# Graph network on one core: seven buffers for x W, stores first, last products on GpSimd

**Trace summary.** How to read it: one execution, slowest core, us unless ns; L and a number is a source line. 1 busy time by engine, 2 the same in 40 slices (tenths; PEclk the granted TensorE clock), 3 DMA queues, 4 the chain that set the end, 5 groups by cost and what they waited for, 6 DMA issues and landing times.

```text
span 3276.7 us, 35389 instructions
## 1 busy us (share of the span) xinstructions
PE 2323.7 (71%) x13074; PEld 1461.7 (45%) x13074; DVE 1558.1 (48%) x2581; ACT 497.5 (15%) x798; POOL 1636.4 (50%) x1757
## 2 busy tenths in 40 slices
PE   3565666666665666676656567667667989999996
PEld 2343444444443444444434344444444544455553
DVE  2554555455554555555555555555554531222115
ACT  1011111111111111111111111111111221111113
POOL 5565666666665666666666656666664110002211
PEclk6566666666666667667677676867777999999998
DMA  6232232323333343433344344444435988876661
GB/s 204 57 87 81 85 96 80 106 84 100 100 105 89 102 121 98 118 104 109 111 136 117 101 116 121 135 121 134 136 113 122 248 294 301 294 269 243 250 241 40
DMA packets 456700, 456.22 MB, mean 139 GB/s; under 512 B 163573, under 2 KB 402250, under 8 KB 456522
## 3 DMA queue, kind: packets, MB, share of 16 engines
q1 hardware_dynamic: 237358, 281.24, 25.8%
q0 software_dynamic: 52832, 109.16, 12.5%
q10 hardware_dynamic: 166332, 63.48, 8.0%
HBM read 368.61 MB, written 85.13 MB: 138 GB/s over the span
## 4 chain that ended last, share of the span: by engine, by line
another core or an unknown queue 40%; PE 37%; issue 8%; ACT 7%; DVE 3%; POOL 3%; DMA 2%; SPq 0%; ACTq 0%; DVEq 0%; POOLq 0%
PE pb L1504 8%; PE pb L1505 8%; ACT tmp L1631 6%; PE pb L1373 5%; PE pb L1400 4%; PE pb L1363 4%; POOL big L721 3%; PE pb L1379 2%; PE pb L1321 2%; PE pb L1432 2%; PE pb L1522 1%; DMA big<-at 1%; DVE big L831 0%; DVE big L833 0%
## 5 line engine op out<-in xcount | busy, mean ns | idle before, releaser
L721 POOL DMA_INDIRECT big<-xw,big x1612 | 1522.9, 945 | 959.9 <-issue 577.4
L905 DVE TENSOR_TENSOR big<-pb,big 128x512 f32<-128x512 f32 x404 | 260.0, 685 | 1037.3 <-remote 628.2
L1400 PEld LDWEIGHTS pb<-big 128*128 128x128 f32 x3232 | 545.3, 257 | 373.8 <-issue 354.4
L1373 PE MATMUL pb<-big 128*128 128x98 f16 x3136 | 269.0, 245 | 618.9 <-ACT tmp L1631 527.3
L1400 PE MATMUL pb<-big 128*128 128x64 f32 x3232 | 585.3, 346 | 147.3 <-issue 137.9
L1631 ACT CAST tmp<-pb 128x784 f16<-128x784 f32 x392 | 318.3, 812 | 2023.1 <-remote 1570.2
L1373 PEld LDWEIGHTS pb<-big 128*128 128x128 f16 x3136 | 228.0, 122 | 696.2 <-issue 392.7
L831 DVE TENSOR_TENSOR big<-pb,big 128x2048 f16<-128x2048 f32 x196 | 447.4, 2283 | 0.8
L1321 PE MATMUL pb<-big 64*128 64x512 f32 x808 | 318.2, 874 | 108.4 <-DVE big L905 89.5
L833 DVE TENSOR_TENSOR big<-pb,big 128x1568 f16<-128x1568 f32 x196 | 348.7, 1779 | 0.0
L1379 PE MATMUL pb<-tmp,ident 128*128 128x392 f16 x784 | 237.2, 443 | 0.0
(11 more groups left out here) (230 smaller groups left out, 1598.2 us busy)
## 6 DMA issues: line engine op xcount, KB each, us to landing
at<-tmp SPq DMA_DIRECT2D x196, 392.0 KB
big<-at SPq DMA_DIRECT2D x24, 3200.0 KB, 10.8
big<-at SPq DMA_DIRECT2D x24, 3072.0 KB, 19.8
big<-at ACTq DMA_DIRECT2D x32, 896.0 KB
big<-xw,big POOLq DMA_INDIRECT x1612
big<-in_ea SPq DMA_DIRECT2D x202, 64.0 KB
big<-at SPq DMA_DIRECT2D x13, 896.0 KB
big<-at ACTq DMA_DIRECT2D x24, 336.0 KB
```

The costliest lines, as they stand in the source:

```text
L721: nc.gpsimd.indirect_dma_start(gath[:, T8 * (n % NG) + t % T8, :], None, xw_d, bass.IndirectOffsetOnAxis(ap=src_i[:, t:t + 1], axis=0)).th ...
L905: nc.vector.tensor_tensor(msg[:, T8 * (n % 2) + 4 * q:T8 * (n % 2) + 4 * q + 4, :], PB[:, q, :].rearrange("p (t f) -> p t f", f=D), gath[: ...
L1373: last = nc.tensor.matmul(PB[:, 4 + g, i * KW:i * KW + KW], hot_lo[:, at_pair, :], hot_key[:, at_pair, :], start=True, stop=True)
L1400: last = nc.tensor.matmul(PB[:, 2 + n % 2, 0:WIN], msg[:, T8 * (n % 2) + t, :], hot_win[:, T8 * (n % 2) + t, :], start=(t == 0), stop=(t = ...
```

**Timings so far.**

| what | before |
|---|---|
| three runs, us | 3285.05, 3293.5, 3304.88; median 3293.5 |
| profiled execution: time / span, us | 3278.54 / 3276.7 |
| mean granted TensorE clock | 0.752 of full speed |
| PE / DVE / ACT / POOL busy, us | 2323.7 / 1558.1 / 497.5 / 1636.4 |
| first gather issued, us | 31.56 |
| GpSimd's gathers in a row from there, one per | 1.25 us |
| last norm: VectorE's sums of one tile to those of the next | 4.02 us |
| last norm: ScalarE's seven row operations of a tile | 2.79 us, and 0.30 for the root |
| last store issued, us | 3272.52 |

**Computes.**

```python
def L0(x, src, dst, edge_attr):
    msg = (x @ W)[src] * (edge_attr @ edge_w)
    return segment_sum(msg, dst) + b
def L1(x): ...   # mean over in-neighbours, two products
def L2(x): ...   # degree-normalised sum, one product
def L3(x):
    z = tanh(segment_sum((x @ gcn_w)[src] * norm, dst) + gcn_b)
    g = sigmoid(z @ gate_w + gate_b)
    out = relu((1 - g) * (x @ lin_w + lin_b) + g * z)
    return (out - out.mean(0)) * rsqrt(out.var(0) + eps) * bn_gamma + bn_beta
x = layernorm(x + L0(x)); x = layernorm(x + L1(x))
x = layernorm(x + L2(x)); x = layernorm(x + L3(x))
```

**Modification.**

1. x W is evicted into seven buffers at the start of the large room instead of four, so that no eviction waits for a store. SyncE issues each store before the small loads of the edge weights and attributes, which now go between the stores; the load of the destinations goes behind them, as do the one of the window table and the store of the first edges. VectorE waits for the stores before it writes the first one-hot tile into that room.
2. In the general path of TensorE a Python loop over seven tiles becomes a hardware loop.
3. In the last norm the products with the scale row are made by VectorE for tiles 0 and 1, ahead of the loop, and by GpSimd for tiles 2 to 6.
4. The last tile is normalised in place in x, and stored from there; the wait for the older store falls away.

```diff
--- before.py
+++ after.py
@@ -332,6 +332,7 @@
         s_bn_pool = sem("bn_pool")
         s_bn_y = sem("bn_shifted_y")
         s_bn_sum = sem("bn_summed")
+        s_bn_scaled = sem("bn_rows_scaled")
 
         block = ctx.enter_context(nc.Block())
         LAST_BANK = [0] + [(1, 4, 5)[i % 3] for i in range(NCK - 1)]
@@ -393,7 +394,8 @@
         POOL_ALL = 2 + 6 * 2 * NPAIR
         aggr_at, shift_at = [], []
         xT = y_room[:, 0:NB, :].rearrange("p b f -> p (b f)")
-        xwS = gath
+        xwS = BIG[:, 0:NT * T8 * D * 2].bitcast(F32).rearrange("p (t f) -> p t f", f=D)
+        assert NT * T8 * D == NG * T8 * D + 2 * T8 * D + 2 * T8 * WIN
 
 
 
@@ -583,21 +585,20 @@
                 sp.dma_start(bias_l0[:, :], vec_d[0, B_L0, :].rearrange("(f o) -> f o", o=1)).then_inc(s_in["w"], 16)
             sp.dma_start(src_i, src_d).then_inc(s_in["src"], 16)
             sp.dma_start(half_i, half_d.broadcast_to([P, NH])).then_inc(s_in["edges"], 16)
-            sp.dma_start(dst_i, dst_d).then_inc(s_in["edges"], 16)
-            sp.dma_start(win_tab[:, :], half_d).then_inc(s_in["edges"], 16)
-            sp.wait_ge(s_const, 1)
-            for t in range(T8):
-                sp.dma_start(edge_w[ED * t:ED * t + ED, t, :], w_d[7, 0:ED, :]).then_inc(s_in["edge_w"], 16)
-            for n in range(NG):
-                sp.dma_start(ea[:, n, :], ea_d[n]).then_inc(s_ea[n], 16)
-
             for t in range(NT):
                 sp.wait_ge(s_rowev, 2 * t + 2)
                 sp.dma_start(xw_d[t * BT * P:(t + 1) * BT * P, :].rearrange("(b p) f -> p b f", p=P),
-                             xwS[:, T8 * (t % 4):T8 * (t % 4) + BT, :]).then_inc(s_rowst[t % 4], 16)
-                if t == NT - 2:
-                    sp.wait_ge(s_first, 2)
-                    sp.dma_start(first_d.rearrange("(p b) o -> p (b o)", b=NPB), run_edge[:, :]).then_inc(s_run, 16)
+                             xwS[:, T8 * t:T8 * t + BT, :]).then_inc(s_rowst[t % 4], 16)
+                if t == 0:
+                    sp.wait_ge(s_const, 1)
+                if 1 <= t <= 4:
+                    for k in (2 * t - 2, 2 * t - 1):
+                        sp.dma_start(edge_w[ED * k:ED * k + ED, k, :], w_d[7, 0:ED, :]).then_inc(s_in["edge_w"], 16)
+                    sp.dma_start(ea[:, t - 1, :], ea_d[t - 1]).then_inc(s_ea[t - 1], 16)
+            sp.dma_start(dst_i, dst_d).then_inc(s_in["edges"], 16)
+            sp.dma_start(win_tab[:, :], half_d).then_inc(s_in["edges"], 16)
+            sp.wait_ge(s_first, 2)
+            sp.dma_start(first_d.rearrange("(p b) o -> p (b o)", b=NPB), run_edge[:, :]).then_inc(s_run, 16)
             sp.wait_ge(s_run, 16)
             with nc.allow_non_contiguous_dma(reason="3200 numbers, once"):
                 sp.dma_start(first_edge[:, :], first_d.rearrange("(b p) o -> p (b o)", p=P)).then_inc(s_firstin, 16)
@@ -661,8 +662,8 @@
             def store(t, s, p):
                 sp.wait_ge(Wk[f"xn{s}"], p + 1)
                 if p is NT // 2 and s == 0:
-                    sp.dma_start(out_d[t * BT * P:(NB - 1) * P, :].rearrange("(b p) f -> p b f", p=P), xn[s][:, 0:BT - 1, :]).then_inc(Wk[f"st{s}"], 16)
-                    sp.dma_start(out_d[(NB - 1) * P:N, :], xn[s][0:LAST, BT - 1, :]).then_inc(Wk[f"st{s}"], 16)
+                    sp.dma_start(out_d[t * BT * P:(NB - 1) * P, :].rearrange("(b p) f -> p b f", p=P), x[:, t * BT:NB - 1, :]).then_inc(Wk[f"st{s}"], 16)
+                    sp.dma_start(out_d[(NB - 1) * P:N, :], x[0:LAST, NB - 1, :]).then_inc(Wk[f"st{s}"], 16)
                 else:
                     sp.dma_start(out_d[bass.ds(t * (BT * P), BT * P), :].rearrange("(b p) f -> p b f", p=P), xn[s]).then_inc(Wk[f"st{s}"], 16)
 
@@ -759,6 +760,9 @@
                     nc.gpsimd.tensor_tensor(sum_2, sum_2, off_pivot[:, h:h + 2, :], ALU.add).then_inc(s_bn_pool, 1)
                     done += 1
                     pool.wait_ge(s_bn_pool, done + 1)
+            pool.wait_ge(s_bn, 14)
+            for t in range(2, NT):
+                nc.gpsimd.tensor_tensor(blocks(x, t), blocks(x, t), bn_row[:, 3, :].unsqueeze(1).broadcast_to([P, BT, D]), ALU.mult).then_inc(s_bn_scaled, 1)
 
         @block.vector
         def _(v):
@@ -792,6 +796,8 @@
             nc.vector.tensor_copy(cols[:, 0:P], cols_pf[:, :])
             nc.vector.tensor_copy(cols[:, P:P + KW], cols_key[:, :]).then_inc(s_tab, 1)
             v.wait_ge(s_tab, 4)
+            for h in range(3):
+                v.wait_ge(s_rowst[h], 16 * ((NT + 3 - h) // 4))
 
             def window_hot(n):
                 at_tile = T8 * (n % 2)
@@ -1265,10 +1271,9 @@
             def wide(row):
                 return row.unsqueeze(1).broadcast_to([P, BT, D])
 
+            scaled = [bn_at(nc.vector.tensor_tensor(blocks(x, t), blocks(x, t), wide(k_row), ALU.mult)) for t in range(2)]
             for t in range(NT + 2):
                 at_t = slice((t - 2) * BT, (t - 1) * BT)
-                if t < NT:
-                    scaled = bn_at(nc.vector.tensor_tensor(blocks(x, t), blocks(x, t), wide(k_row), ALU.mult))
                 if t >= 2:
                     v.wait_ge(s_bn_act, t)
                     recip_at = bn_at(nc.vector.reciprocal(rstd[:, at_t], rstd[:, at_t]))
@@ -1281,7 +1286,10 @@
                     v.wait_ge(s_bn, recip_at)
                     shift_at.append(bn_at(nc.vector.scalar_tensor_tensor(out=shift[:, at_t], in0=mean_var[:, at_t, 0], scalar=-1.0, in1=rstd[:, at_t], op0=ALU.mult, op1=ALU.mult)))
                 if t < NT:
-                    v.wait_ge(s_bn, scaled)
+                    if t < 2:
+                        v.wait_ge(s_bn, scaled[t])
+                    else:
+                        v.wait_ge(s_bn_scaled, t - 1)
                     v.wait_ge(s_bn_y, t + 1)
                     for q, (b0, b1) in enumerate(((0, 4), (4, BT))):
                         here = x[:, t * BT + b0:t * BT + b1, :]
@@ -1293,9 +1301,8 @@
                         last = nc.vector.bn_aggr(mean_var[:, (t - 1) * BT + b, :], stats[:, t % 2, b, :])
                     aggr_at.append(bn_at(last))
             v.wait_ge(s_bn, shift_at[NT - 1])
-            v.wait_ge(s_walk[4]["st0"], 16 * (NT // 2))
             for b in range(NB - BT, NB):
-                last = nc.vector.tensor_scalar(xn[0][:, b - (NB - BT), :], x[:, b, :], rstd[:, b:b + 1], shift[:, b:b + 1], ALU.mult, ALU.add)
+                last = nc.vector.tensor_scalar(x[:, b, :], x[:, b, :], rstd[:, b:b + 1], shift[:, b:b + 1], ALU.mult, ALU.add)
             last.then_inc(s_walk[4]["xn0"], 1)
 
         @block.tensor
@@ -1475,12 +1482,12 @@
             with pe.If(g_off > 0):
                 pe.wait_ge(s_y, NCH)
                 general_pe(pe, 0)
-                for t in range(NT):
-                    pe.wait_ge(s_redo["act"], 2 + 2 * t)
+                with pe.Fori(0, NT) as t:
+                    pe.wait_ge(s_redo["act"], t * 2 + 2)
                     for b in range(BT):
                         last = nc.tensor.transpose(PB[:, 2 + b // 4, b % 4 * P:b % 4 * P + P], xn[0][:, b, :], ident[:, :])
                     last.then_inc(s_redo["pe"], 1)
-                    pe.wait_ge(s_redo["dve"], REDO_ROWS + 5 * t + 2)
+                    pe.wait_ge(s_redo["dve"], t * 5 + (REDO_ROWS + 2))
                     for b in range(BT):
                         last = nc.tensor.matmul(PB[:, 4 + b // 4, b % 4 * P:b % 4 * P + P], xnT[:, b, :], wts[:, W_R1, :], start=True, stop=True)
                     last.then_inc(s_redo["pe"], 1)
@@ -1610,10 +1617,7 @@
             for t in range(NT):
                 for q, nb in ((0, 4), (1, BT - 4)):
                     act.wait_ge(s_rowxw, 2 * t + q + 1)
-                    if t >= 4 and q == 0:
-
-                        act.wait_ge(s_rowst[t % 4], 16 * (t // 4))
-                    nc.scalar.copy(xwS[:, T8 * (t % 4) + 4 * q:T8 * (t % 4) + 4 * q + nb, :], PB[:, 2 * (t % 2) + q, 0:nb * P].rearrange("p (b n) -> p b n", n=P)).then_inc(s_rowev, 1)
+                    nc.scalar.copy(xwS[:, T8 * t + 4 * q:T8 * t + 4 * q + nb, :], PB[:, 2 * (t % 2) + q, 0:nb * P].rearrange("p (b n) -> p b n", n=P)).then_inc(s_rowev, 1)
 
             for h in range(4):
                 act.wait_ge(s_rowst[h], 16 * ((NT + 3 - h) // 4))
```

**Outcome.** About level: a run takes 0.36% more time than it did.

The changed kernel takes 3304.17 us (median of 28 runs, 3288.48 to 3316.24), the kernel before 3293.15 us in the same comparison (28 runs, 3279.21 to 3305.45). The ratio is 1.0036, 95% interval 1.0024 to 1.0048: slower by 0.36%, some 12 us (8 to 16). Single runs of one kernel are spread over 26 to 28 us, so single profiles can't be compared by their ends, only by what happens at fixed points.

The account below looks back on a forecast made before the run. Only head and tail of the 3,277 us span can move the end, as the middle (edge loop, then matmuls) is untouched. 3293.5 - 5 (head) - 2.5 (tail) = 3286 us, range 3268 to 3303.

Parts of the forecast that it names:

- 5 us gained at the head: Start of the kernel: first gather at about 26 instead of 31.56, gathers then back to back, 5 us carried to the end.
- 2.5 in the last norm: Tail of the kernel: ideal gain 5 to 6 us, less 3 to 4 lost at its start, net 2.5 us.
- strongest rival on the slower side: VectorE queues behind GpSimd products, gathers meet moved index load: tail loses 5 us, head gives 1, 3298 us; no own chance.
- The earlier gather: Head: ScalarE no longer waits for buffers, last store leaves at about 20.5 to 21.5, first gather at about 26.
- The loss at its start: Start of the last norm: five GpSimd products run beside VectorE's shift row and first two products, 3 to 4 us lost.
- two terms: Last norm: without VectorE's 1.06 us product a tile takes about 3.1 instead of 4.02; the 2.62 us store wait goes.
- The loop on TensorE: General path of TensorE: the loop stands in a branch that is not taken, effect zero.

Follow-up runs that it names:

- The new head alone: Part 1 of the change (seven buffers, stores first, other loads behind) alone in the kernel before: 3323.54 us, ratio 1.0040.
- the tail alone: Parts 3 and 4 of the change (products by GpSimd, last rows in place) alone in the kernel before: 3307.82 us, ratio 0.9998.

**Why the prediction was wrong.**

The forecast was 3286 us, 0.2% faster, from 5 us gained at the head and 2.5 in the last norm. The measured time was 3304.17 against 3293.15, ratio 1.0036 (1.0024 to 1.0048): slower.

**The main cause of the slowdown is GpSimd's wait for a 12.5 KB load that the change moved behind a large one.** This load brings back the first edges, 3200 numbers that SyncE has stored to DRAM before and from which GpSimd takes the addresses of the edge slots. Before, their store stood between the last two stores of x W; now it stands behind all of them and behind two further loads, and the load back follows it. So the load was issued at 32.72 us instead of 29.52, 2.5 us behind ScalarE's 3.2 MB load of x instead of 1.2 us ahead of it, and it took 17.4 us to land instead of 4.3. GpSimd issues in order, and its first load of edge slots, which needs these numbers, stands ahead of the gathers of step 1 of the edge loop: it stood idle for 9.5 us, and step 5 of the loop came 11.0 us later. The new head alone in the old kernel gave the whole loss, 1.0040 (1.0022 to 1.0057), with step 5 9.8 us behind a kernel with the old head on the same chip. Two independent repairs of the changed kernel each took it away: the load of x made to wait for the first edges, 1.0006 (0.9990 to 1.0022), and the slots loaded one step later with the loads left as they were, 1.0002 (0.9984 to 1.0021).

**The step that failed** is "the first gather can come at about 26. From there the gathers are issued back to back, so I carry 5 us to the end". The second half has the mechanism wrong: GpSimd's gathers were not issued back to back, with 9.5 us of waiting between those of step 0 and those of step 1. The prediction followed x W and did not follow the second thing that GpSimd waits for, the first edges, though the diff moves them. Its strongest rival on the slower side did name a collision of gathers with "the moved index load", but priced it as 4 us of the gain lost; the real collision is between the load of the first edges and that of x, and costs 9.5 us of waiting beyond the gain.

**The earlier gather**, the first half, was mis-sized. ScalarE no longer waited for a buffer and had the last tile out at 20.55, as forecast. But the change also puts two loads of edge weights and one of attributes between stores, and SyncE spent 1.9 to 4.0 us on each such group, so that it issued the last store at about 25.3, not at 20.5 to 21.5. That store took 4.80 us to land instead of 3.80, and the first gather came at 31.03, 0.5 us earlier instead of 5. With all small loads behind the stores, and x behind the first edges, the first gather did come at 27.77. What that is worth at the end stayed inside the spread (0.9997, 0.9979 to 1.0014), so whether an earlier gather is carried to the end is open.

**The last norm** gave 0 instead of 2.5 us: 42.1 us from the finished scale row to the end in both kernels, and the tail alone in the old kernel at 0.9998 (0.9978 to 1.0018). The loss at its start was forecast at 3 to 4 us and measured 3.9: beside GpSimd's products a 128x128 operation of VectorE took 2.04 us instead of 0.29, and its two products 5.74 us together instead of about 2.1. GpSimd took 2.4 us a product there, where 1.5 to 2 had been estimated. What was forecast too large is the gain, by two terms. A tile took 3.50 us, not about 3.1: with the product gone VectorE hands the variances to ScalarE and waits for the root to come back (VectorE idle 0.37 us a tile, ScalarE 0.50), so the two take turns in one chain. And the 2.62 us that the last rows had waited for an older store gave only 1.5 us at the last store. Freed of the wait VectorE ended at 3287.0, but SyncE issues in order and ScalarE's last tile was ready only at 3287.34; the last store left 8.7 us after the start of the last sum instead of 10.3, and from it to the end it took 5.3 us instead of 4.2. The page "SBUF — State Buffer" of the Trainium skill, section "SBUF: two separate sides", says that a VectorE operation with two SBUF inputs and a GpSimd operation that reads SBUF hold their shared port for a whole instruction, one after the other. The traces agree: the operations with two SBUF inputs grew, while the sums that take one input from PSUM stayed at 1.14 us beside GpSimd, and with GpSimd's products begun after VectorE's two the first sum came 3.9 us earlier and the stretch took 39.1 us instead of 42.1 (one profile).

**The loop on TensorE** was put at zero. The head alone, which has not this part, gives the whole loss, and the two repaired kernels, which have it, take the time of before: nothing of its own can be measured.

**What to carry to other kernels.**

When a diff reorders loads, list for every engine that works in order the first instruction that needs each moved load, the small ones too, and look what large transfer of another queue now stands before it; a 12.5 KB load cost some 11 us here, more than the 5 us hoped for from seven buffers. A store "issued first" is only as early as the issues that stand between the stores: here they took 0.4 to 1.8 us each. Work moved to GpSimd should begin when VectorE has done its short two-input operations on the critical chain, not when its data are ready.

**What was not expected of the hardware.**

- A load of 3200 four-byte numbers from SyncE's queue landed in 3.8 to 4.3 us when it was issued ahead of ScalarE's load of 3.2 MB, and in 16.6 to 17.7 us when that load had been issued 2.3 to 3.1 us before it. SyncE's next load then took 14.22 us to issue instead of 2.37.
- In the first steps VectorE stood idle once for 39 us (before, until 100.90, at step 2) and once for 32 us (after, until 121.16, at step 3), though the gathers of that step had been issued long before. In all eight profiles VectorE went on, from this wait or the later of two, 7.2 to 8.4 us after GpSimd had issued its last gather and stopped for a free buffer (before: 93.7 and 100.90; after: 113.0 and 121.16). Why was not tried. It makes the first steps irregular, and may be why a shift of 9.4 us at the gathers shows as 11.0 at step 5.
- The runs of one kernel are spread over 26 to 28 us, and the long loop has much of it: two profiles on one chip whose steps 5 were 0.1 us apart (120.35 and 120.22) were 17.3 us apart at step 100.
